# Block build: the low part of the counts is subtracted by DVE instead of by PE and ACT

### What does this kernel compute?

```python
# E = 100000 edges, N = 3125 nodes; dst = int(N * u**2), sorted
x = x + L0(relu(layernorm(x)), w, src, dst)   # weighted mean over neighbours, both ways, GRU gate
x = x + L1(relu(layernorm(x)), src, dst, w)   # 3 hops: segment_sum(w * X[dst], src)
x = x + L2(relu(layernorm(x)), src, dst)      # 4 orders: segment_sum(X[src], dst) / degree, attention
x = x + L3(relu(layernorm(x)), src, dst, ea)  # edge messages, relu, sum, update
```

### What does the change do?

In blocks 9 to 24 DVE computes the low part in one instruction, counts in PSUM minus high part in SBUF, written as bf16. PE's product by the negative identity and ACT's copy of the low part are left out there. DVE does it for the window two earlier, after the tiles of the present one and ahead of its moves and row sums; the last two windows come behind the last row sums. Blocks 0 to 8 are as before, but for the last two windows of block 8, which are done in block 9.

```diff
+            def low(w, j, parity):
+
+                v.wait_ge(s_high, w + 1)
+                v.wait_ge(s_low, w)
+                v.tensor_tensor(in_block(cnt[parity][1], j), in_psum(count_bank(j, parity), j), in_block(cnt[parity][0], j),
+                                ALU.subtract).then_inc(s_low, 1)
+
             def block_of(d, parity, pair, how, slot):
                 for j in range(WPB):
                     e = d * (WPB // 2) + j // 2
                     spans.tiles(d, j, parity, how, one(j % 2, e))
+                    if parity is not None and how == PAIR:
+                        low(d * WPB + j - 2, *before(d, j, parity, 2)[:2])
                     if parity is not None:
                         if 1 <= j <= NG and j - 1 in MOVES[0]:
                             move(v, v.tensor_copy, d - 1, *slot, 0, j - 1)
@@ end of DVE's program
                 row_sums(NB - 1, 0, i)
+            for j in (WPB - 2, WPB - 1):
+                low(NW - WPB + j, j, 0)
@@ ACT
-                    if j >= 2 or parity is not None:
+                    if (j >= 2 or parity is not None) and how != PAIR:
                         low(w - 2, *before(d, j, parity, 2)[:2])
...
-            for j in (WPB - 2, WPB - 1):
-                low(NW - WPB + j, j, 0)
@@ PE
-                        if j >= 2 or parity is not None:
+                        if (j >= 2 or parity is not None) and how != PAIR:
                             rest(w - 2, *before(d, j, parity, 2)[:2])
...
-            for j in (WPB - 2, WPB - 1):
-                rest(NW - WPB + j, j, 0)
```

### What did one profiled run look like?

One profiled execution on the slowest core, in us unless ns is written; L12 is line 12 of the kernel. 1 busy time (PEld: TensorE's weight loads), 2 busy tenths in 40 slices (PEclk: granted clock), 3 DMA queues, 4 the chain that ended last, 5 costly groups with the idle time before them and its releaser, 6 DMA issues. The chain is left out here.

```text
span 3756.0 us, 88102 instructions
## 1 busy us (share of the span) xinstructions
PE 3351.3 (89%) x23534; PEld 2436.9 (65%) x23535; DVE 1468.0 (39%) x4294; ACT 1270.1 (34%) x4020; POOL 856.6 (23%) x928
## 2 busy tenths in 40 slices
PE   5989999999998899997899999999967887888887
PEld 3656666777754444443799999998745555555555
DVE  7877777777720400003442111113322232333333
ACT  6766777778820400003432221123311111111111
POOL 2000000000020000000000000001277777777775
PEclk8999999999999999997999999999988898889999
DMA  3012222333368297791343222224233333333332
GB/s 67 18 51 68 68 84 85 102 103 117 104 172 212 70 231 189 188 221 46 79 124 102 76 76 76 76 73 118 68 78 79 79 78 79 77 77 79 78 77 71
DMA packets 118672, 367.65 MB, mean 98 GB/s; under 512 B 32906, under 2 KB 74360, under 8 KB 105766
## 3 DMA queue, kind: packets, MB, share of 16 engines
q1 hardware_dynamic: 89572, 310.74, 30.7%
q0 software_dynamic: 25664, 51.90, 6.2%
q10 hardware_dynamic: 3154, 1.60, 0.2%
HBM read 280.52 MB, written 83.62 MB: 97 GB/s over the span
## 5 line engine op out<-in xcount | busy, mean ns | idle before, releaser
L2348 POOL DMA_INDIRECT edge_rows<-src_table,src_idx x784 | 761.9, 972 | 239.9 <-issue 238.6
L2492 ACT ACTIVATE edge_act<-edge_ps 128x512 f32<-128x512 f32 x196 | 117.1, 597 | 892.4 <-PE edge_ps L2450 892.4
L2464 PEld LDWEIGHTS edge_ps<-edge_hot,edge_act 128*128 128x128 f32 x1760 | 263.7, 224 | 157.9 <-issue 157.2
L2450 PE MATMUL edge_ps<-edge_rows,ident 128*128 128x512 f32 x392 | 267.8, 771 | 104.5 <-DMA edge_rows<-src_table,src_idx 103.7
L1190 PE MATMUL prop_ps<-rows,y 125*128 125x500 f32 (+1 forms) x798 | 307.9, 544 | 17.5 <-DMA rows<-adj_rows 10.6
L821 PE MATMUL build_ps<-build_place 128*128 128x325 bf16 (+1 forms) x1380 | 298.9, 298 | 4.9 <-ACT build_place L749 3.0
L749 ACT ACTIVATE build_place<-build_place,w 128x128 f32<-128x128 bf16 x690 | 259.9, 405 | 121.3 <-DVE build_place L704 88.5
L2464 PE MATMUL edge_ps<-edge_hot,edge_act 128*128 x1760 | 282.2, 312 | 5.5 <-issue 4.6
L2442 PE MATMUL edge_ps<-m_store,edge_hot_t 125*128 x2640 | 228.1, 230 | 55.2 <-issue 35.3
L704 DVE TENSOR_SCALAR build_place<-key_id,lane,one_w 128x128 f32<-128x128 f16 x690 | 236.4, 343 | 85.9 <-PE build_ps L821 41.5
L1190 PEld LDWEIGHTS prop_ps<-rows,y 125*128 125x128 f32 x798 | 143.7, 192 | 179.6 <-issue 152.8
(11 more groups left out here) (379 smaller groups left out, 5815.9 us busy)
## 6 DMA issues: line engine op xcount, KB each, us to landing
rows<-adj_rows SPq DMA_DIRECT2D x62, 1367.2 KB
cnt_panels<-build_cnt SPq DMA_DIRECT2D x50, 683.6 KB
adj_rows<-rows SPq DMA_DIRECT2D x25, 1367.2 KB
n<-cnt_panels SPq DMA_DIRECT2D x40, 683.6 KB
orders_panel<-cnt_panels SPq DMA_DIRECT2D x40, 683.6 KB
edge_dst_row<-dst_rows SPq DMA_DIRECT2D x196, 125.0 KB
h<-cnt_panels SPq DMA_DIRECT2D x20, 683.6 KB
edge_rows<-src_table,src_idx POOLq DMA_INDIRECT x784
```

What stands on the lines that cost most here:

```text
L2348: pool.indirect_dma_start(rows[s][:, i, :], None, dr.table, bass.IndirectOffsetOnAxis(ap=g.src_idx[:, t:t + 1], axis=0)).then_inc(s_rows[s ...
L2450: pe.matmul(ps[:, s, :], g.ident[:], rows[s][:].rearrange("p a k -> p (a k)"), start=False, stop=True, skip_group_check=True).then_inc(s_p ...
L2464: last = pe.matmul(bank, act[s][:, i, :], hot[:, bass.ds(here, 1), i * B:(i + 1) * B].rearrange("p a k -> p (a k)"), start=i == 0, stop=i ...
```

### How long did it take before?

| | |
|---|---|
| time, median of 3 | 3737.18 us |
| the profiled execution's span | 3756.0 us |
| build, by the first and last product of a tile | 52.5 to 1041.9 us |
| blocks 9 to 24, about | 540 to 1043 us |
| busy from 700 to 800 us: PE, DVE, ACT | 97.20, 75.32, 83.45 us |
| granted PE clock from 700 to 800 us | 1.00 of full |
| DMA share from 700 to 800 us | 0.29 |

### What happened to the run time?

The kernel now needs 0.53% less time.

The kernel takes 3718.96 us, the median of 8 runs (3713.86 to 3735.78), against 3739.36 us for 8 runs of the kernel before (3730.82 to 3748.77). The ratio is 0.9947, with a 95% interval of 0.9930 to 0.9963: some 20 us faster. The two profiled executions lie 44 us apart (3756.0 and 3712.0 us): the first is slower than all eight timed ones, the second was the fastest of its eight. So the stage is compared, not the span.

The account below looks back on a forecast made before the run. PE was taken to set the pace in blocks 9 to 24. 39 us for the products plus 7 for their wait, less about 17 given back by DVE, saves 29 us: 3709 us, range 3684 to 3740.

Parts of the forecast that it names:

- 39 us for the product: On PE in blocks 9 to 24: removing 162 products by the negative identity, priced at 0.24 us each, saves 39 us.
- 7 for the wait ahead of it: On PE in blocks 9 to 24: the wait ahead of the removed products goes too, up to 7 us.
- 17 that a busier DVE gives back: In blocks 9 to 24: DVE's subtractions make tiles late for PE, giving back a third of the gain, about 17 us.
- the gain of 46 us: On PE in blocks 9 to 24: 39 us of removed products plus 7 us of the wait ahead of them.
- Faster by over 0.5%: Whole kernel: the outcome held likeliest, chance 0.62, against 0.25 for within 0.5% and 0.13 for slower.
- the saving on PE moves the end one for one: Behind blocks 9 to 24: nothing after the build changes, so the saving shortens the whole kernel by the same amount.
- a late first tile behind each row sum: Windows with a row sum: DVE, 0.48 us more loaded per window, brings the next first tile late; part of 17 us.
- The subtraction's own price: On DVE in blocks 9 to 24: about 0.48 us per subtraction of 312 columns, 78 us for all 162.
- The wait for the high part: On DVE ahead of each subtraction: the high part was copied a window earlier, so this wait should be empty.
- ACT's relief: ACT loses 162 copies of about 0.45 us, closing part of PE's gaps for its scaled operand; effect kept small.
- The strongest way to the other side: Each subtraction delays the next first tile: 78 us of DVE less 46 of PE, 32 us slower, 3769 us; slower chance 0.13.

### Why was the prediction right, and where its sum was off?

The forecast was 3709 us, 0.75% faster: 39 us for the product and 7 for the wait ahead of it, less 17 that a busier DVE gives back, 29 us in all. Measured were 3718.96 us in a range of 3684 to 3740, 0.53% faster, and 21.9 us in the stage, blocks 9 to 24. The direction and the two opposing effects were right. Their sizes were not: the gain of 46 us measured 28.6, and the loss of 17 us measured 6.7. Both were too large, and that the sum came out near is in part luck, since the errors go against each other. "Faster by over 0.5%" was met by a hair; the interval of the ratio, 0.9930 to 0.9963, lies on both sides of it.

**The main cause: PE sets the pace in blocks 9 to 24, and its product by the negative identity, which the change removes, cost the kernel 25 to 29 us.** Leaving out that product alone shortened the stage from 492.0 to 463.4 us; putting it back into the changed kernel lengthened the stage from 470.1 to 495.0 us. Subtracting on DVE instead, with ACT's copy gone, takes 6.7 us of this back: the stage is 463.4 us with the product left out alone and 470.1 with the whole change.

**The product's time on PE was priced right, but it was taken for the gain.** It was priced at 0.24 us from the start of the product to the start of the next instruction, not at the 420 to 442 ns that the profile lists, 39 us in all. PE's busy time fell by 40.2 us. By the listed durations one would have promised 70 us. The step that was too large is that the saving on PE moves the end one for one: of 37.6 us that PE was less busy with the product left out alone, the stage gave 28.6, since PE stood idle for 9.0 us more.

At 300 columns the product takes 0.22 us from its start to the next, at 325 it takes 0.24. The Trainium skill ("TensorE: Matmul & The Clock Gate", section "Back-to-back issue gap") gives N/2.4 + 2.5 ns as the gap of one isolated warm product; an estimate worked out from this is 138 ns at 325 columns. The tile products agree: in the kernel before two of them start at 1034.05 and 1034.19 us, where the granted clock is full, the level of 2.4 GHz. The product by the negative identity does not; it reads and writes with strides, and the trace decides. That the strides are the reason was not tried.

**The wait of 7 us ahead of the product was wrongly counted as a gain.** 6.7 us of waits stood ahead of the product before, and the prediction let them go with it. They are at one place, the last window of every second block, and stayed there: 6.6 us before, 9.1 us with the product left out alone. The timeline of the kernel before, in its last such window (start, duration, instruction, idle time before it and what ended it):

```profile
1039.20 0.30 PE L813 MATMUL build_ps<-build_place 128*128 128x325 bf16 x1
1039.82 0.35 DVE L704 TENSOR_SCALAR build_place<-key_id,lane,one_w 128x128 f32<-128x128 f16 x1 [1.03 <-issue]
1040.30 0.37 DVE L706 TENSOR_SCALAR build_place<-key_id,key,win_base 128x326 bf16<-128x326 f16 x1
1040.66 0.44 PE L829 MATMUL build_ps<-build_cnt,build_minus 128*128 128x325 bf16 x1 [0.74 <-issue]
1040.91 0.34 PE L813 MATMUL build_ps<-build_place 128*128 128x325 bf16 x1
```

The same window of the changed kernel:

```profile
1014.11 0.30 PE L822 MATMUL build_ps<-build_place 128*128 128x325 bf16 x1 [0.21 <-DVE build_place L706]
1014.68 0.35 DVE L704 TENSOR_SCALAR build_place<-key_id,lane,one_w 128x128 f32<-128x128 f16 x1 [0.72 <-issue]
1014.94 0.36 DVE L706 TENSOR_SCALAR build_place<-key_id,key,win_base 128x326 bf16<-128x326 f16 x1
1016.16 0.31 PE L822 MATMUL build_ps<-build_place 128*128 128x325 bf16 x1 [1.34 <-DVE build_place L706]
```

Before, PE stood still between the first tile and the product, and the profile named nothing (issue). After, it stands still between the first tile and the next, and the profile names DVE's key operand. But that operand was written at 1014.94 + 0.36 = 1015.30 us, and PE began at 1016.16. The cause is another one. PE's program loads four count registers in that window, between the first tile and what follows, and the trace lists these loads in PE's sequencer, with their duration in ns (least, median, most) and their start in us. In this window, before and after:

```profile
L552 PEldq TENSOR_LOAD <-counts x1: 1247/1247/1247, 1039.4 to 1039.4; - x1
L552 PEldq TENSOR_LOAD <-counts x1: 1502/1502/1502, 1014.4 to 1014.4; - x1
```

In the kernel before, all eight loads in such a window take 1.0 to 1.5 us, and the product starts 0.06 us after the load's end. The same load in other windows, where transposes follow, takes 0.33 us and shows no such pause. So the load is the pause, and leaving out the product could not take it away; why the load is slow in this window was not tried. A wait that ends just before an instruction is not that instruction's wait, and it does not go away with it.

**The 17 us to be given back measured 6.7 us,** net of what the lost copy spares ACT. The prediction said that DVE, close to nine tenths busy (88% measured), would bring a late first tile behind each row sum. That DVE's load counts is shown: with the subtraction cut to one row in 12 or 13, the changed kernel's stage went from 470.1 to 460.9 us; with the row sums thinned instead, to 459.1 us; with a second subtraction added, to 492.9 us. But the lateness is not behind every row sum. DVE does the row sums in windows 3, 5, 7, 9 and 10 of a block's ten. Added up over the timelines, PE's idle time grows in the last window of the blocks (6.9 to 14.0 us) and in the first two (10.5 to 22.8 us), and not in windows 3 to 9 (6.6 to 5.7 us). By the code PE has neither transposes nor products with `h` to do in the last and the first window.

PE stands idle for 18.3 us more after the change, and this happens to be near the 17, but it is another quantity: 9.0 us of it came with the product left out alone, with nothing added to DVE. There, with DVE's work thinned below what it was before the change, the stage still took 458.8 us and PE stood idle for 29.5 us, against 24.1 us with the product in place. Of these 5.4 us, 3.2 us lie in the pause at the load of the registers, which grew from 6.6 to 9.8 us: the product had filled a part of it. In the changed kernel the waits for ACT's copy of the weights add to this, 7.9 us against 1.1 before; no run took them apart.

**The subtraction's own price was right.** 0.48 us was forecast from copies out of PSUM of other sizes; 467 and 493 ns were measured. The wait for the high part was forecast as empty, and DVE stood 0.1 us ahead of the subtractions.

**ACT's relief was held small, and nothing speaks against it.** The gain was there in full with ACT still copying. With the product still done by PE, handing ACT's copy to DVE as a subtraction made the stage 3.0 us longer than before the change (495.0 against 492.0). The relief without the subtraction was not measured.

**The strongest way to the other side,** that each subtraction would stand in the path in full, 78 us of DVE against 46 of PE, did not come. Even a second subtraction, on a DVE that was 88% busy, cost 22.8 us for 53.9 us of work, 0.42 us for each. Much of the added work went into DVE's waits for PE.

### What carries over to other kernels?

Price a matmul that is to be removed by the distance from its start to the next start, then expect only part of it (here 25 to 29 of 40 us): pauses that the engine has anyway, which the removed work filled, stay, and waits for the other engines come up behind it. Before you move work to an engine with a quarter of its time idle, look at what it idles for: a lead over the pacing engine is not free time, and what it is worth grows with the engine's load. Here each microsecond put on DVE or taken from it moved the end by 0.12 us where DVE was 70 to 77% busy, by about 0.26 us between 81 and 88%, and by 0.42 us between 88 and 95%. Look also at where the work lands: the late tiles came almost only at the end and the start of a block, where PE has little other work. Do not credit a removed instruction with the wait ahead of it until you know what ended that wait.

### What did the runs show of the hardware that was not expected?

A load of four registers from SBUF can leave its engine idle for about a microsecond. On PE it takes 329 ns at least, 332 in the median and 1488 at most (36 loads in the kernel before), on DVE 345, 352 and 1403 ns (63 loads). DVE's pause of 1.03 us in the timeline of the kernel before stands behind a load of 1403 ns, begun at 1038.0 us. The Trainium skill ("DMA: Bandwidth & Descriptors", section "Latency and other measured facts") gives about 600 ns as the floor of a `tensor_load`; the loads of these traces lie below it in the median, so the measurement decides.

A subtraction of 25 columns from PSUM takes 261 ns, and one of 300 takes 467: cutting the work to a twelfth saved 44% of the time. From 300 to 325 columns the same instruction grows by 26 ns, 1.04 ns a column, as the copies out of PSUM do. From 25 to 300 columns the slope is 0.75 ns a column, but there the pattern of addresses changes as well.

One stop of PE of 3 to 4.5 us shows once in the stage of every trace, near its middle (in the timeline 4.2 us ahead of the product at 812.8 us before, 3.7 us ahead of the one at 797.9 us after). It stands ahead of block 17, where the loop over blocks 9 to 24 begins its second pass of eight blocks, and the trace of the kernel before lists there, in PE's sequencer, the branch of that loop with 3941 ns:

```profile
L678 PEldq COMPARE_BRANCH  x1: 3941/3941/3941, 808.2 to 808.2; - x1
```

In the other seven traces the same branch takes 3.39 to 3.95 us, while DVE's and ACT's branches there take under 0.1 us. Why PE's takes so long stays open.
